# Two changes of order in a mixer with routed experts: the down projection and the ranking on TensorE, choosing and normalising on VectorE

### What is the reference?

```python
h = tok(x, pe)                                   # 8 x 2048 x 128
h = h + mixer(layernorm(h))                      # up, conv, silu, q/k/v, gates, heads, down
xf = layernorm(h)
logits = xf @ Wr.T + br
top2_prob, top2_idx = top_k(softmax(logits), 2)
comb = zeros(n, e).at[rows, top2_idx].add(top2_prob)
o = gelu(xf @ W1 + b1) @ W2 + b2                 # per expert
h = h + einsum('ne,end->nd', comb, o)
```

### What does the change do?

In TensorE's slot the down projection of the previous step now stands ahead of the ranking product, directly behind the first half of the scores. In VectorE's slot the choice of experts now stands ahead of the normalising of rows. No instruction is added or removed, and the tail is as it was.

```diff
@@ TensorE, slot
                 score(st, 0)
+                if pv.exists:
+                    project_down(pv, False)
                 if ppp.exists:
                     rank(ppp)
-                if pv.exists:
-                    project_down(pv, False)
                 score(st, 1)
@@ VectorE, slot
                     bias_gates(nx, (2, 3))
+                if ppp.exists:
+                    choose(ppp)
                 if pp.exists:
                     normalise_rows(pp)
-                if ppp.exists:
-                    choose(ppp)
                 weigh_scores(st, range(0, 4))
```

### What did one profiled run look like?

How to read it: one execution, slowest core, us unless ns; L and a number is a source line. 1 busy time by engine, 2 the same in 40 slices (tenths; PEclk the granted TensorE clock), 3 DMA queues, 4 the chain that set the end, 5 groups by cost and what they waited for, 6 DMA issues and landing times. The chain is left out here.

```text
span 1910.5 us, 34208 instructions
## 1 busy us (share of the span) xinstructions
PE 1495.8 (78%) x10371; PEld 1183.9 (62%) x10371; DVE 1303.4 (68%) x4076; ACT 841.7 (44%) x2062; POOL 950.4 (50%) x945
## 2 busy tenths in 40 slices
PE   2498898989889999898989899897299998894000
PEld 1377767777777767777677777776267776563000
DVE  4278888888888888898888888887633334443222
ACT  1354455545554455544655455542045554442000
POOL 1322465455554555555655555545500007776776
PEclk8699999999998999899999998998599999998555
DMA  3522223332233322333233322341234346665333
GB/s 88 167 83 98 106 99 110 109 128 95 95 119 115 111 94 101 104 127 110 98 109 113 126 94 95 120 133 49 83 118 134 132 147 194 202 207 157 96 107 88
DMA packets 128077, 222.65 MB, mean 117 GB/s; under 512 B 20895, under 2 KB 84677, under 8 KB 123845
## 3 DMA queue, kind: packets, MB, share of 16 engines
q1 hardware_dynamic: 85509, 123.93, 18.9%
q0 software_dynamic: 30912, 76.07, 14.0%
q10 hardware_dynamic: 11520, 20.98, 2.9%
HBM read 160.29 MB, written 60.61 MB: 116 GB/s over the span
## 5 line engine op out<-in xcount | busy, mean ns | idle before, releaser
L1636 POOL DMA_INDIRECT expert_rows<-slot_out,slot_idx x256 | 245.5, 959 | 275.8 <-issue 274.6
L1581 POOL TENSOR_SCALAR_AFFINE_SELECT decay<-decay 128x2048 f32<-128x2048 f32 x64 | 126.8, 2001 | 425.2 <-DMA decay<-stab_dram 425.2
L1593 POOL DMA_INDIRECT slot_in<-xn,slot_i x256 | 274.9, 1074 | 99.0 <-issue 74.1
L1422 ACT ACTIVATE decay<-decay,cols 128x128 f32<-128x128 f32 x1024 | 308.2, 387 | 21.6 <-POOL decay L1581 21.6
L722 PE MATMUL bank<-v,decay 128*128 128x132 f32 x2048 | 278.9, 283 | 7.9 <-DVE decay L985 7.9
L722 PEld LDWEIGHTS bank<-v,decay 128*128 128x128 f32 x2048 | 250.7, 192 | 14.9 <-DVE decay L985 11.6
L859 PE MATMUL bank<-tile_xT,w_now 128*128 128x512 f32 x320 | 165.6, 643 | 23.2 <-DVE tile_xT L1275 22.5
L985 DVE TENSOR_TENSOR decay<-bank,decay 128x512 f32<-128x512 f32 x256 | 160.5, 682 | 19.9 <-PE bank L695 13.5
L867 PE MATMUL bank<-w_now,hidden 128*128 128x128 f32 x1280 | 156.4, 276 | 0.0
L1556 POOL DMA_INDIRECT x_rows<-table_x,x_idx x132 | 127.7, 968 | 56.7 <-issue 55.0
L1556 POOL DMA_INDIRECT po_rows<-table_po,po_idx x128 | 125.6, 982 | 57.1 <-issue 55.6
(11 more groups left out here) (186 smaller groups left out, 2777.9 us busy)
## 6 DMA issues: line engine op xcount, KB each, us to landing
decay<-stab_dram SPq DMA_DIRECT2D x32, 2048.0 KB, 7.1
tile_rows<-slot_in SPq DMA_DIRECT2D x80, 256.0 KB
slot_out<-tile_out ACTq DMA_DIRECT2D x80, 256.0 KB
h<-h_sb SPq DMA_DIRECT2D x32, 256.0 KB, 2.7
h_again<-h SPq DMA_DIRECT2D x32, 256.0 KB
out<-out_rows SPq DMA_DIRECT2D x32, 256.0 KB, 2.9
slot_in<-xn,slot_i POOLq DMA_INDIRECT x256, 2.2
expert_rows<-slot_out,slot_idx POOLq DMA_INDIRECT x256
```

Source lines behind the costliest of these rows:

```text
L1422: last = A.activation(e, e, ACT.Exp, bias=cols[st.g][:, 0, b * NH + h:b * NH + h + 1])
L1581: Q.affine_select(out=m, in_=m, compare_op=ALU.is_ge, fill=MASKED, base=0, pattern=[[0, GH // 2], [1, L]], channel_multiplier=-1).then_inc ...
L1593: Q.indirect_dma_start(out=slot_in[:, :], out_offset=bass.IndirectOffsetOnAxis(ap=slot_i[st.g][:, j:j + 1], axis=0), in_=xn[st.g][:, j % G ...
L1636: Q.indirect_dma_start(out=expert_rows[st.g][:, j, :], out_offset=None, in_=slot_out[0:rows, :], in_offset=bass.IndirectOffsetOnAxis(ap=sl ...
```

### What were the times without the change?

| | |
|---|---|
| time, median of 3 runs | 1909.72 us (1902.98 to 1915.86) |
| the profiled execution | 1912.62 us, span 1910.5 us |
| mean granted TensorE clock | 0.897 |
| PE busy in the span | 1495.8 us (78%) |
| DVE busy | 1303.4 us (68%) |
| ACT busy | 841.7 us (44%) |
| POOL busy | 950.4 us (50%) |

### What was expected?

Waits bound the kernel, neither TensorE nor DVE being full. From 1912.62 us, less 23.1 for cold steps (clock fallen), less 3.0 for the last step, plus 1.8 for remaining falls: 1888.3; half of 2.9 off gives 1887, range 1878 to 1900.

### Did it help?

New time over old: 0.985, so faster.

The changed kernel takes 1884.06 us (median of 4, 1882.01 to 1886.62) against 1910.4 of the kernel before beside it: ratio 0.985, 95% interval 0.9814 to 0.9886. The forecast was 1887, range 1878 to 1900. The profiled execution has a span of 1884.5 us against 1910.5.

The account below looks back on a forecast made before the run.

Parts of the forecast that it names:

- Two kinds of steps, and the cold ones become nearly warm: In 28 steps, sixteen with a clock fall take 1.44 us more than twelve at full clock; removing this saves 23.1 us.
- The cold step that the prediction shows: Step with a clock fall: down projection takes 3.76 us instead of 2.03, and DVE waits 2.63 us at residual and weighing.
- Number and price of the falls that stay: Clock falls left in the 28 steps, now hitting the heads: 9 taken at 0.2 us each, adding 1.8 us.
- The slack that should swallow it: TensorE's wait for the columns behind the heads, 19.9/24 = 0.83 us, absorbs that much of a fall's lateness.
- TensorE's new waits: Between down projection and heads, three waits of 0.15, 0.4 and 0.7 us remain on TensorE.
- The early choice is worth nothing in a usual step, and 1.4 us at a late scatter: DVE's choice ahead of normalising: no gain usually; where normalising waits for a scatter, 1.4 us of choosing fits in.
- The last step: Its waits of 2.09 us for the scatter and 2.08 for the projection shrink: 3 us saved, bounds 1.4 and 3.5.
- the one for the last head product: DVE's wait in every step of the 28, 26.8 us in all, called its largest; its growing would show the forecast wrong.
- the fourth case: Slower: a fall arrives with the heads in every step, through two of four batches; 64 us more, 1951; chance 0.06.
- the case by the rule: The wait does not cause the falls: they stay in 16 steps at the old place, 6.4 us, 1892 in all; chance 0.10.
- the prediction's own reading: Filling TensorE's 1.43 us empty wait for the choice with full-width products takes clock falls away; forecast chance 0.62.

Follow-up runs that it names:

- the wait kept: Down projection ahead of the ranking but made to wait for DVE's choice, DVE's order as before, against the kernel before: 1900.32 us, ratio 0.9941.
- TensorE's half alone: Only the down projection moved ahead of the ranking, DVE still normalising first, against the kernel before: 1889.62 us, ratio 0.9873.
- the filled kernel: Kernel before, old order on both engines, plus 4 unread full-width products in TensorE's wait between first scores and ranking: 1895.75 us, ratio 0.9926.
- DVE's half: Only the choice moved ahead of normalising, TensorE still ranking first, against the kernel before: 1882.52 us, ratio 0.9836.
- the kernel with choice and logits moved: Kernel before with the choice ahead of normalising and router logits kept inside DVE's wait for the last head product: 1862.04 us, ratio 0.9726.

### Why was the prediction right, and where a size was off?

*Two kinds of steps, and the cold ones become nearly warm.* Right. The term was 23.1 us less 1.8 for the falls that stay, 21.3; measured 24.8. The difference is in the price of a fall that stays and in the warm steps, 38.24 instead of 38.33. The 1.44 us a cold step is a mean over two sizes: ten of the sixteen show a clock of 0.96 and take 39.18, six show 0.87 to 0.92 and take 40.76. The cold step that the prediction shows took 41.20, so its 2.63 us of waits are not the usual loss.

*Number and price of the falls that stay.* Nine were taken, as an estimate between none and 28; there were 8. That the number came out is luck: its reason was that the filling of the wait takes falls away, and in the new order 8 and 9 steps have a fall with the wait kept. The price was 0.2 us, bounds 0 to 0.5; it is 38.34 - 38.24 = 0.1, which is within the spread of the warm steps. The slack that should swallow it is in the row: TensorE's waits for the columns went from 24 times to 20 and from 19.9 to 15.9 us.

*TensorE's new waits.* In the right places, off by up to 0.3 us: ahead of the second scores 0.15 was expected and 11.3/28 = 0.4 found, inside them 0.4 and in the row above 2.35 - 1.72 = 0.63, ahead of the gates 0.7 and 16.4/28 = 0.59. None of them shows in DVE's waits.

*The early choice is worth nothing in a usual step, and 1.4 us at a late scatter.* The first part is shown by TensorE's half alone. The second was mis-sized: a late step in the old order of DVE costs 3.3 us in the filled kernel, since the choice's delay also empties TensorE and brings a fall, and the profiled executions with that order have none to four of them. DVE's half, which the prediction counted as a small help, is worth 1889.6 - 1884.1 = 5.5 us beside the other (medians that stand against different runs; the profiles show 1074.73 - 1071.56 = 3.2 in the 28 steps and 0.7 in the last). By itself it does the whole, since it shortens the wait ahead of the ranking. The prediction did not see that: it asked only what this half adds to the other.

*The last step*, 3.0 taken, bounds 1.4 and 3.5, measured 2.0. What the prediction named came in full: from normalising to the state decay it took 10.51 us before (1308.56 to 1319.07, and the cut of the steps), and 6.94 after, 3.6 less, as the timeline of DVE shows:

```profile
1282.63 1.11 DVE L1065 TENSOR_SCALAR xn<-h_sb,ln_mv,ln_rstd 128x128 f32<-128x128 f32 x4 [2.12 <-DMA slot_in<-xn,slot_i]
1283.66 2.48 DVE L985 TENSOR_TENSOR decay<-bank,decay 128x512 f32<-128x512 f32 x4
1286.05 0.68 DVE L967 TENSOR_TENSOR h_sb<-bank,po_rows 128x512 f32<-128x512 f32 x1
```

But normalising began 27.72 us behind the cut instead of 26.14, 1.6 later. POOL, which issues the scatter, is as late already ahead of it: its masking of the decay weights (L1581), which waits for a DMA, begins 1265.28 - 1254.91 = 10.37 us behind the cut instead of 1291.23 - 1282.42 = 8.81. Its rows, after and before:

```profile
1265.28 3.97 POOL L1581 TENSOR_SCALAR_AFFINE_SELECT decay<-decay 128x2048 f32<-128x2048 f32 x2 [12.09 <-DMA decay<-stab_dram]
```

```profile
1291.23 3.96 POOL L1581 TENSOR_SCALAR_AFFINE_SELECT decay<-decay 128x2048 f32<-128x2048 f32 x2 [12.01 <-DMA decay<-stab_dram]
```

*Not in the sum:* 2.7 us won ahead of the 28 steps and 3.5 lost behind them. All the experiments' profiles reach the third step's cut at 180.2 to 184.8, the kernel before at 186.06, so that profile was long there. Of the 2.7 us 1.7 lie in the step ahead of the 28, before and after:

```profile
146.60:186.06 39.46, 35.20 (x249) 27.96 (x249) 32.45 (x82) 19.85 (x52) 13.84 (x13) 0.91 0.28 95
```

```profile
145.58:183.35 37.77, 33.83 (x249) 26.99 (x249) 32.12 (x82) 19.86 (x52) 13.87 (x13) 0.95 0.30 99
```

A fall at the v and gate products (L670) lasts longer in this execution of the kernel before than in the others; the change moves nothing there, as ranking and choosing begin only later. What moves the stretch behind was not tried. The misses cancel in part: +3.5, -1.0, +2.7 and -3.5 leave 1.7 us of the 26.0. That the time came within 3 us of the forecast is so far luck.

*Two readings that the argument does not need.* DVE's largest wait in the 28 steps is not the one for the last head product but 37.4 us, in which the gate biases (L949) wait for ScalarE, the same in both kernels. And the longest cold step took 41.83 us, not 40.63; by it the fourth case would stand at 3.5 us a step and 98 in all.

*The rule.* The prediction set the trace against what the Trainium skill ("TensorE: Matmul & The Clock Gate", section "Why this matters for your kernels") says of idle gaps, and gave the case by the rule 0.10. By that rule the falls would have stayed. They went with 1.16 us of filling in an otherwise unmoved kernel, from 16 to 1; and 8 falls stayed in the changed kernel, where no wait of this stretch is above 1.0 us. Here the measurement decides against it. It decides in part against the prediction's own reading, too: with the wait kept and dense products behind it, the falls went from 16 to 8 and 9. What stood around the wait mattered, not the wait's length alone.

### What carries over to other kernels?

Sort steps of one loop by granted clock before looking for a cause: two kinds of step lengths show what a fall costs, and the waits that only the cold kind has show which work stands behind it. Then there are two cures, and either did here: shorten the wait so that dense products follow the thin ones (few rows of contraction, or few columns) nearly at once, which left 2 falls instead of 16; or place the urgent products ahead of the wait, so that a fall hits work that has slack, which left 9 falls that cost little. A small operation that another engine waits for belongs in its own engine's nearest wait: keeping the logits inside one gave 22 us more, beside 26 for the whole change.

### What did the runs show of the hardware?

The clock fell in the changed kernel in 8 of 28 steps after a stretch of ranking and 32-row scores in which no wait was longer than 1.0 us, and in none of 28 of the kernel with choice and logits moved, though TensorE waits there up to 1.5 us for ScalarE, between the turning of k and the products of v. Its row in TensorE's waits of that kernel's 28 steps, whose clock is 1.00 throughout:

```profile
PE bank L670 <- ACT xm L1396: 21.3, 23, 1.5
```

In the kernel before, too, a wait of nearly the same length stands in each of the 28 steps between full-width products, where no fall follows it. It stands between the two halves of the turning of x, ahead of the q and k products; its row in one step:

```profile
828.25 0.63 PE L612 MATMUL bank<-ident,x_rows 128*128 128x128 f32 x4 [1.31 <-DVE logits L1070]
```

All 16 falls there come behind the 1.4 us and more for the choice. So a fall is not read from the longest gap. Nor do full-width products around a wait keep the clock up by themselves: in the two steps ahead of the 28, the clock of the kernel with choice and logits moved fell at the v and gate products, behind waits of about 1.0 and 1.38 us with the turning of k between them. The two rows of the first:

```profile
128.63 1.09 PE L655 MATMUL bank<-ident,kT 128*128 128x128 f32 x8 [1.01 <-ACT kT L1390]
131.10 5.20 PE L670 MATMUL bank<-wvg,xm 128*128 128x272 f32 x14 [1.38 <-ACT xm L1396]
```

Which part of such a stretch the clock answers to, the runs do not show.
